# Joined window products, two-part sums added by TensorE, and a product group moved between scaling and halving

## The edit

The window table and the windows are held image by image rather than with two images side by side, so that three taps of a group lie 32 floats apart: the three products of a group become one instruction of 864 elements. A window is loaded in two transfers with runs of 640 bytes in place of one with runs of 1280. In C1 `halve` and `sum_up` become one addition (`part`) that leaves two partial sums, and TensorE adds them: for each group of taps it makes two accumulating transposes in place of one. In paired steps the last product group of a dense unit comes between the scaling and the addition of the next unit.

```diff
 DENSE = 26
 SH = 5
-RUN = SH * R2
+RUN = SH * C
 EDGE = 200
 WENT = ENTRIES + EDGE
...
             return ARENA[:, at:at + n]
 
+        PARTS = [SUM, arena(1620, 2 * TAPS * C).rearrange("p (s k c) -> p s k c", s=2, k=TAPS)]
+
         def offset_weights(at, s):
             return arena(at, TAPS * IMG * NO[s]).rearrange("p (k o) -> p k o", k=TAPS)
 
         WOFF = [offset_weights(0, L0), offset_weights(648, C1), offset_weights(7088, C2)]
-        WIN = [arena(2268 + 1600 * i, 1600).rearrange("p (d f) -> p d f", d=SH) for i in range(2)]
+        WIN = [arena(2268 + 1600 * i, 1600).rearrange("p (im d f) -> p im d f", im=2, d=SH) for i in range(2)]
         PROD = [arena(5468 + 864 * i, 864).rearrange("p (s c) -> p s c", s=9) for i in range(GROUPS)]
 
...
         def table_block(half, i, windows):
             np_ = columns(i)
+            if windows:
+                to = TB[i % NTB][0:np_, :, :].rearrange("p b (im j c) -> p (b im) j c", im=2, j=BT)
+                return (to[:, :, half * 3:(half + 1) * 3, :],
+                        BTP[half][0:np_, 0:6 * R2].rearrange("p (j b c) -> p b j c", j=3, b=IMG))
             to = TB[i % NTB][0:np_, :, half * 3 * R2:(half + 1) * 3 * R2]
-            j = 3 if windows else 6
-            return (to.rearrange("p b (j c) -> p b j c", j=j),
-                    BTP[half][0:np_, 0:6 * R2].rearrange("p (j b c) -> p b j c", j=j, b=2))
+            return (to.rearrange("p b (j c) -> p b j c", j=6),
+                    BTP[half][0:np_, 0:6 * R2].rearrange("p (j b c) -> p b j c", j=6, b=2))
 
         block = ctx.enter_context(nc.Block())
...
                     for e in tb_evac:
                         sp.wait_ge(e, m + 1)
+                    np_ = columns(i)
                     if windows:
-                        dst = wtabs[seg.p // 2].ap().rearrange("(b e) f -> b (e f)", b=2)
+                        dst = wtabs[seg.p // 2].ap().rearrange("(b e) f -> b (e f)", b=IMG)
+                        src_, run = TB[i % NTB][0:np_, :, :].rearrange("p b (im f) -> p (b im) f", im=2), BT * C
                     else:
                         dst = tables[seg.table].rearrange("(b e) f -> b (e f)", b=2)
-                    at, run, np_ = i * 128 * BT * R2, BT * R2, columns(i)
+                        src_, run = TB[i % NTB][0:np_, :, :], BT * R2
+                    at = i * 128 * run
                     dst = dst[:, at:at + np_ * run].rearrange("b (p f) -> p b f", f=run)
-                    sp.dma_start(dst, TB[i % NTB][0:np_, :, :]).then_inc(stored[i % NTB], 16)
+                    sp.dma_start(dst, src_).then_inc(stored[i % NTB], 16)
 
             def windows_ready(h):
...
 
             def window(seg, i, tt):
-                first = seg.p % 2 * WENT + tt * 128 + 1
-                tiles = bass.AP(wtabs[seg.p // 2], first * R2, [[256 * R2, DENSE], [R2, 128], [PW * R2, SH], [1, RUN]])
-                sp.dma_start(WIN[tt][:, :, :], tiles[bass.ds(i, 1)].rearrange("n p d f -> (n p) d f")).then_inc(win_loaded[tt], 16)
+                for im in range(2):
+                    first = (seg.p % 2 * 2 + im) * WENT + tt * 128 + 1
+                    tiles = bass.AP(wtabs[seg.p // 2], first * C, [[256 * C, DENSE], [C, 128], [PW * C, SH], [1, RUN]])
+                    sp.dma_start(WIN[tt][:, im, :, :], tiles[bass.ds(i, 1)].rearrange("n p d f -> (n p) d f")).then_inc(win_loaded[tt], 16)
 
             def next_windows(seg, i):
...
             sp.wait_ge(pads_zeroed, 1)
             for h in range(HALVES):
-                edge = bass.AP(wtabs[h], ENTRIES * R2, [[2 * R2, EDGE // 2], [WENT * R2, 2], [1, 2 * R2]])
-                sp.dma_start(edge, PADS[2][0:EDGE // 2, 0:4 * R2].rearrange("p (b f) -> p b f", b=2)).then_inc(win_edge, 16)
+                edge = bass.AP(wtabs[h], ENTRIES * C, [[2 * C, EDGE // 2], [WENT * C, IMG], [1, 2 * C]])
+                sp.dma_start(edge, PADS[2][0:EDGE // 2, 0:4 * R2].rearrange("p (b f) -> p b f", b=IMG)).then_inc(win_edge, 16)
             def load_strip(si, tt):
                 sp.wait_ge(xo_stored, 64 * (si + 1))
...
                         pe.wait_ge(z.summed, UNITS * m + b + 1 + UNITS)
                         pe.wait_ge(z.samp_ready, step.v + b + 1)
-                        for gr in range(GROUPS):
-                            last = nc.tensor.transpose(RED[b % 2][0:TPG * C, gr * 128:(gr + 1) * 128],
-                                                       SUM[:, b % 2, TPG * gr:TPG * (gr + 1), :].rearrange("p k c -> p (k c)"),
-                                                       IDENT[:, :])
-                        last.then_inc(z.reduced, 1)
+                        if z is main and step.seg.s == C1:
+                            on.add_parts(RED[b % 2], b)
+                        else:
+                            for gr in range(GROUPS):
+                                last = nc.tensor.transpose(RED[b % 2][0:TPG * C, gr * 128:(gr + 1) * 128],
+                                                           SUM[:, b % 2, TPG * gr:TPG * (gr + 1), :].rearrange("p k c -> p (k c)"),
+                                                           IDENT[:, :])
+                            last.then_inc(z.reduced, 1)
                         if b == 2:
                             on.project_images(step, 0)
...
                     on.project_images(step, 1)
 
+                def add_parts(red, b):
+                    for gr in range(GROUPS):
+                        for part in range(2):
+                            last = nc.tensor.matmul(red[0:TPG * C, gr * 128:(gr + 1) * 128],
+                                                    PARTS[b % 2][:, part, TPG * gr:TPG * (gr + 1), :].rearrange("p k c -> p (k c)"),
+                                                    IDENT[:, :], start=(part == 0), stop=(part == 1), is_transpose=True)
+                    last.then_inc(main.reduced, 1)
+
                 def turn_beside(step, b):
                     pe.wait_ge(main.summed, UNITS * step.i + b + 1 + UNITS)
                     pe.wait_ge(main.samp_ready, step.v + 2 * b + 1)
-                    for gr in range(GROUPS):
-                        last = nc.tensor.transpose(RED[0][0:TPG * C, gr * 128:(gr + 1) * 128],
-                                                   SUM[:, b % 2, TPG * gr:TPG * (gr + 1), :].rearrange("p k c -> p (k c)"),
-                                                   IDENT[:, :])
-                    last.then_inc(main.reduced, 1)
+                    on.add_parts(RED[0], b)
 
                 def reduce_beside(dense, b):
...
                     pe.wait_ge(main.summed, UNITS * step.i + b + 1 + UNITS)
                     pe.wait_ge(main.samp_ready, step.v + (1, 3, 5, 6)[b])
-                    for gr in range(GROUPS):
-                        last = nc.tensor.transpose(RED[0][0:TPG * C, gr * 128:(gr + 1) * 128],
-                                                   SUM[:, b % 2, TPG * gr:TPG * (gr + 1), :].rearrange("p k c -> p (k c)"),
-                                                   IDENT[:, :])
-                    last.then_inc(main.reduced, 1)
+                    on.add_parts(RED[0], b)
 
                 def project_units(step, units, sampled):
...
                                             op=ALU.add).then_inc(z.halved, 1)
 
+                def part(m, b):
+                    g = G[:, b]
+                    dve.wait_ge(main.scaled, UNITS * m + b + 1)
+                    dve.wait_ge(main.reduced, UNITS * m + b + 1)
+                    nc.vector.tensor_tensor(out=PARTS[b % 2][:, :, :, :], in0=g[:, :, 0:2 * C].rearrange("p k (s c) -> p s k c", s=2),
+                                            in1=g[:, :, 2 * C:].rearrange("p k (s c) -> p s k c", s=2), op=ALU.add).then_inc(main.summed, 1)
+
                 def sum_up(z, m, b):
                     g = G[:, b]
-                    dve.wait_ge(z.halved, UNITS * m + b + 1)
+                    dve.wait_ge(z.halved, UNITS * (m - C1_TILES if z is main else m) + b + 1)
                     dve.wait_ge(z.reduced, UNITS * m + b + 1)
                     nc.vector.tensor_tensor(out=SUM[:, b % 2], in0=g[:, :, 0:C], in1=g[:, :, C:2 * C],
...
                     for b in range(UNITS):
                         on.scale(z, m, step.q, b)
-                        on.halve(z, m, b)
-                        on.sum_up(z, m, b)
+                        if z is main and seg.s == C1:
+                            on.part(m, b)
+                        else:
+                            on.halve(z, m, b)
+                            on.sum_up(z, m, b)
                         if b == 1:
                             for tile_ in step.before:
...
                         on.scale(main, m, q, b)
                         on.weight_half(half, im, 1)
-                        on.halve(main, m, b)
+                        on.part(m, b)
                         on.weight_half(half, im, 2)
                         on.weight_half(half, im, 3)
-                        on.sum_up(main, m, b)
```

(27 more changed lines are left out.)

## What the kernel has to compute

```python
x = x + relu(batchnorm(deform_conv(gn(x), offset = conv3x3(gn(x)))))            # "L0"
y = gn(x)
o, m = split(conv3x3(y))                       # 18 offsets and 9 masks a pixel
out = gelu(batchnorm(deform_conv(y, o, sigmoid(m))))                            # "C1"
o, m = split(conv3x3(out))
out = batchnorm(deform_conv(out, o, sigmoid(m))) + y                            # "C2"
x = x + gelu(out)
```

## Baseline

| what | value |
| --- | --- |
| time, median of 3 runs | 6852.37 us (6847.77 to 6854.86) |
| profiled execution, own time / span | 6857.4 us / 6855.5 us |
| busy share of the span | PE 88%, PEld 69%, DVE 70%, ACT 32%, POOL 67% |
| GpSimd's gathers | 4752, 970 ns each, 4608.5 us |
| 160 to 560 us, dense steps alone | of 400 us: PE 354.87, DVE 337.37 busy |
| 2600 to 3000 us, mixed steps | of 400 us: PE 337.57, DVE 305.97, POOL 295.38 busy |
| 3800 to 4200 us, last pair of C1 | of 400 us: PE 357.66, DVE 220.42, POOL 304.35 busy |
| a dense step and the paired step behind it | first products of two dense steps at 1203.37 and 1252.85 us |
| 200 to 500 us, window loads | 23616 packets, 29.49 MB, 29.1% of 16 DMA engines |

### Profiler output for the unedited kernel

One profiled execution on the slowest core, in us unless ns is written; L12 is line 12 of the kernel. 1 busy time (PEld: TensorE's weight loads), 2 busy tenths in 40 slices (PEclk: granted clock), 3 DMA queues, 4 the chain that ended last, 5 costly groups with the idle time before them and its releaser, 6 DMA issues. The chain is left out here.

```text
span 6855.5 us, 125468 instructions
## 1 busy us (share of the span) xinstructions
PE 6015.5 (88%) x47333; PEld 4757.1 (69%) x47333; DVE 4827.7 (70%) x11440; ACT 2206.7 (32%) x3376; POOL 4622.6 (67%) x4765
## 2 busy tenths in 40 slices
PE   6987988887988988888887898899999989998996
PEld 6886776756776766676754665577777767776775
DVE  7887787866777867777864555467767766676675
ACT  1212222232222232222222322244444444443442
POOL 0005776667777767777767777767777777777776
PEclk9997998988999988999987888899999999998998
DMA  4223333324333323333322222233323323332332
GB/s 149 98 97 115 99 102 104 111 87 130 104 102 103 111 88 98 100 106 96 111 80 77 82 71 67 85 87 92 89 81 104 95 79 99 92 91 78 93 83 75
DMA packets 364107, 653.44 MB, mean 95 GB/s; under 512 B 112008, under 2 KB 270744, under 8 KB 355608
## 3 DMA queue, kind: packets, MB, share of 16 engines
q0 software_dynamic: 152064, 311.73, 16.4%
q1 hardware_dynamic: 211480, 333.92, 15.6%
HBM read 599.16 MB, written 46.15 MB: 94 GB/s over the span
## 5 line engine op out<-in xcount | busy, mean ns | idle before, releaser
L882 POOL DMA_INDIRECT G<-table,IDX x4752 | 4608.5, 970 | 2186.8 <-issue 1929.4
L2247 DVE TENSOR_TENSOR ARENA<-ARENA,OUT 128x288 f32<-128x288 f32 x2808 | 1056.9, 445 | 101.0 <-PE RED L1107 70.8
L1107 PE MATMUL RED<-IDENT,ARENA 128*96 128x128 f32 x7344 | 887.1, 280 | 80.6 <-DVE ARENA L2247 80.2
L1498 ACT ACTIVATE SAMP<-RED 96x384 f32<-96x384 f32 x688 | 334.6, 486 | 1902.0 <-PE RED L1316 814.2
L2062 DVE TENSOR_TENSOR G<-G,WPS 128x1152 f32<-128x1152 f32 x528 | 711.1, 1347 | 297.8 <-DMA G<-table,IDX 296.5
L1107 PEld LDWEIGHTS RED<-IDENT,ARENA 128*96 128x96 f32 x7344 | 819.2, 130 | 133.5 <-issue 122.7
L1297 PE MATMUL BTP<-PAD,ARENA 80*128 x2304 | 751.8, 450 | 57.8 <-issue 32.4
L1059 PE MATMUL OFF<-PAD,ARENA 128*54 128x128 f32 (+1 forms) x10944 | 752.6, 296 | 21.3 <-ACT PAD L1398 15.4
L1176 PE MATMUL BTP<-X 80*128 80x480 f32 x1248 | 650.0, 639 | 135.5 <-ACT X L1442 67.7
L1493 ACT ACTIVATE SAMP<-RED 96x384 f32<-96x384 f32 x528 | 256.9, 487 | 1559.1 <-PE RED L1195 680.4
L1059 PEld LDWEIGHTS OFF<-PAD,ARENA 128*54 128x54 f32 (+1 forms) x10944 | 670.6, 134 | 121.6 <-issue 98.1
(11 more groups left out here) (213 smaller groups left out, 7688.4 us busy)
## 6 DMA issues: line engine op xcount, KB each, us to landing
ARENA<-wtab SPq DMA_DIRECT2D x208, 800.0 KB
G<-table,IDX POOLq DMA_INDIRECT x4752
ARENA<-xo SPq DMA_DIRECT2D x96, 720.0 KB
X<-xo SPq DMA_DIRECT2D x80, 360.0 KB
table<-TB SPq DMA_DIRECT2D x64, 384.0 KB, 2.6
X<-x SPq DMA_DIRECT2D x3, 3200.0 KB, 19.9
out<-X SPq DMA_DIRECT2D x20, 320.0 KB
wtab<-TB SPq DMA_DIRECT2D x16, 384.0 KB, 2.5
```

The costliest lines, as they stand in the source:

```text
L882: pool.indirect_dma_start(G[:, b, k, :], None, tables[seg.table], bass.IndirectOffsetOnAxis(ap=IDX[:, q, b * TAPS + k:b * TAPS + k + 1], a ...
L1107: last = nc.tensor.matmul(RED[b % 2][0:TPG * C, gr * 128:(gr + 1) * 128], PROD[gr][:, sft, :], IDENT[:, :], start=(sft == 0), stop=(sft == ...
L1498: nc.scalar.activation(SAMP[:, x], RED[x][0:TPG * C, 0:GROUPS * 128].rearrange("p (g n) -> p g n", g=GROUPS), ACT.Copy).then_inc(z.samp_re ...
L2247: last = nc.vector.tensor_tensor(out=PROD[gr][:, :, j * C:(j + 1) * C].rearrange("p (dy dx) c -> p dy dx c", dy=3), in0=win[:, gr:gr + 3, ...
```

## A guess before measuring

VectorE and GpSimd in turn were taken as the bound; 104 us from paired steps and 36 us from half-strip steps gave 140 us, two thirds counted as -95 us: 6757 us, range 6685 to 6832.

## Measured

The edit hardly moved the run time (-0.41%).

The change made the kernel faster by 0.41%: 6825.60 us, median of 6 runs (6822.62 to 6829.31), against 6853.61 us for the kernel before beside it; the ratio is 0.9959, with a 95% interval of 0.9946 to 0.9972. The profiled execution of the kernel after has a span of 6825.0 us.

A forecast was written before the change was run, and what follows sets the result against it.

The forecast's parts named there:

- Sizes of the instructions: VectorE's units: sum of 0.37 us dropped; one product of 864 elements about 1.05 us, three of 288 being 3.36 / 3 = 1.12 us.
- The moved group: Paired steps: the product placed behind the scaling hides some 0.05 us of waits.
- VectorE and GpSimd were to take turns as the bound: Between 560 and 3600 us: GpSimd's gathers 45 us a tile, dense plus paired step 49.5 us, GpSimd waiting 224.8 us.
- TensorE's second transposes: Paired steps: at most 0.53 us a unit, 2.1 us a paired step, beside VectorE's work there.
- The paired step was to lose 2.9 us: Paired steps: 0.7 us a unit, 2.9 us a step, 104 us in 36 paired steps.
- The steps with a half strip were to lose 36 us in all: 24 steps with a half strip: each loses 4 x 0.37 us through the dropped sum, 36 us.
- Dense steps gain little: Dense steps: little gain, as TensorE nearly fills them; no size given.
- GpSimd's 45 us a tile were to cap the gain, at two thirds: Of 140 us two thirds counted: GpSimd's 45 us soon bound, and some of the 224.8 us are starts of segments.
- the forecast of nothing to win: From 3600 to 4460 us GpSimd waits 1.5 us only, so nothing can be won there.
- The feared way to slower: TensorE as tight as VectorE: 320 units x 0.53 us = 170 us, half on the path, about 6890 us; slower 0.08.

## Review

### Why the forecast had the direction and missed the size

The main cause of the small result: in the paired steps the moved product group kept TensorE waiting (37 times, 92.1 us in all from 560 to 3400 us; 2.50 us in the step looked at), and in 29 of 33 of them TensorE then ran for a time at half its clock. With the group put back ahead of the scaling, and all else of the change kept, the kernel took 6728.36 us (0.9812 of the time before) instead of 6825.60 us (0.9959): the move cost 97 us of the 125 us that the rest of the change brings.

- **Sizes of the instructions: right.** The forecast took the joined product for 1.05 us and the dropped sum for 0.37 us a unit; the joined product took 1.05 us, three of them 3.02 us where nine products took 3.36 us, and the sum is gone from the timeline.
- **The moved group was taken to hide 0.05 us of waits a unit: this is the step that failed.** It was costed on VectorE alone. VectorE works in order, and in the second of the four units the next tile's offset arithmetic (2 us) stands at the end; the moved group came behind that and behind a scaling of 1.35 us. Ahead of that arithmetic VectorE stood idle for 1.13 us, waiting for the offsets that TensorE transposes; in the old order it makes the product in that gap. TensorE, in order too, had 18 transposes to do meanwhile and then stood still for 2.50 us; behind that its granted clock was 0.53. With just that one group put back the paired step took 25.95 us instead of 28.38 us, and the kernel 6753.33 us. The group was to hide a wait of VectorE; on TensorE it made one.
- **VectorE and GpSimd were to take turns as the bound from 560 to 3600 us: this premise failed too.** With one of the nine products of each tap left out of TensorE's additions, and the work of VectorE and GpSimd as it was, a paired step took 26.30 us instead of 28.38 us (medians) and the kernel 6716.95 us. TensorE's own work and its waits set the length of the step, and the forecast had given TensorE's second transposes no cost in the sum.
- **The paired step was to lose 2.9 us; it lost 0.7 us (median 29.11 to 28.38 us).** Without the move it loses 3.5 us (25.59 us). The kernel before has a hole at the same place: there TensorE waited 3.38 us for the third unit's sum, and its granted clock was 0.62 in the 3.7 us behind that. The change shortens VectorE's chain to that sum, and the move fills the gain with a product. That the 3.5 us lie near the forecast's 2.9 us is in part luck: at that place 12 projections fell from 1.72 to 1.09 us and the 27 transposes behind them from 4.15 to 3.15 us, 1.6 us for a clock that no longer fell, of which the forecast knew nothing.
- **The steps with a half strip were to lose 36 us in all: wrong in sign.** 21 of them grew from 873.2 to 895.0 us in sum. TensorE is busy for 34.1 of the 34.4 us of the shortest of these steps, so the twelve added transposes are the change: four times 0.86 - 0.53 = 0.33 us are 1.3 us, and the shortest ones grew from 34.37 to 35.59 us. With the sums back on VectorE their sum was 869.6 us.
- **Dense steps gain little, as TensorE nearly fills them: right.** Those of the first stage took 16.58 us before and after. With one of the nine products of each tap left out of TensorE's additions they took 15.27 us.
- **GpSimd's 45 us a tile were to cap the gain, at two thirds: not what happened.** Its waits for sums from 560 to 3600 us went from 224.8 to 213.9 us, so its slack stayed; with the group put back they were 89.5 us. What capped the gain was TensorE, by its waits and its lower clock. For the last pair of C1, where GpSimd hardly waits, the forecast of nothing to win holds nearly: it ended 7 us sooner counted from its own start.
- **The feared way to slower**, transposes of 0.53 us for 320 units on the path, happened in small: it is the 22 us of the half-strip steps. It is no general loss, since without the move the same additions on TensorE were worth 49 us (the joined products alone took 6777.14 us, with the additions 6728.36 us; 51 us by the ratios to the kernel before). With the move in place they cost 24 us (6801.41 us with the sums back on VectorE). So the 97 us belong to the move and the additions together; beside the sums on VectorE the move cost 24 us. The clock goes with it: the paired steps spent 116.0 us at the lower level in the changed kernel, 139.9 us with the joined products alone, and 17.1 us with the additions and without the move.

The forecast gain was 95 us, the other parts bring 125 us without the move, and with it 28 us were measured; the time itself lay inside the range, at its upper end.

What stays open: how the gain without the move divides between shorter waits and the clock that no longer falls. The two come together in every run here, and no run holds one of them fixed.

### What to carry to other kernels

When two engines work in order and feed each other, cost a moved instruction on both: what it comes behind on its own engine, and how much work its consumer has left until then. A look at the timeline for the longest other piece of work between the old place and the new one (here the offset arithmetic of the next tile) would have shown it. And a saving on the engine that isn't the pace of a step goes mostly to idle time, as 251 of VectorE's 279 us did here; the pace is the engine whose relief shortens the step, as leaving out a known piece of its work shows.

### What the runs showed of the hardware

One wait of TensorE can cost more than its length. After 2.6 us with 0.16 us of busy time, the next 3.4 us ran at a granted clock of 0.53, which is almost all at 1.2 of the 2.4 GHz; after a stretch of 1.3 us with 0.04 us busy the clock stayed at 1.00. The lower clock added 1.11 + 0.55 = 1.66 us to a wait that was itself 1.24 us longer. The Trainium skill, in TensorE: Matmul & The Clock Gate, What's actually happening, puts it so: "the default state is throttled, and activity releases the throttle." The trace agrees with that, by the 0.53 behind the idle stretch and the 1.00 in the stretch from 1237 us, once TensorE had been at work again.

Window loads in twice as many packets did no harm that these runs show: the first stage's dense steps, which use a window each 8 us, kept their 16.58 us, while the DMA share rose from 0.29 to 0.34 (160 to 560 us).
